# A fused attention and local-attention kernel on eight cores: its first loads in another order and on two queues, a mask's zeros written on chip, products that only keep TensorE at work, and new instruction lists for every engine

## The chip, the cores and the metric

One Trainium2 chip, eight cores. Each core runs the same program on one of the eight sequences of the batch; nothing passes between cores. The metric is device time in microseconds of the slowest core, a median over runs. Times inside an execution come from the hardware profiler and count from the first instruction of the core that is looked at; the page is of core 6, which took longest.

## The reference

`x` is (8, 1024, 256) in float32. Three stages follow each other on every sequence.

```python
# 1: causal attention with one head of 64, then residual and norm
q, k, v = x @ wq + bq, x @ wk + bk, x @ wv + bv
z = softmax(q @ k.T / 8 + triu(-1e11, 1)) @ v @ wo + bo
x1 = norm(x + z)
# 2: two layers, each: shift of half of the columns by one token,
#    8 heads of 64, l2-normed q and k, rotary tables with a decay,
#    attention over a window of 128 and the one before it
h = shift(x1); q, k, v = split(h @ wqkv)
q, k = rotary(l2norm(q) * qs, l2norm(k) * ks)
x = x + local_attention(q, k, v) @ wo
h = layernorm(shift(x)) * g + b
a, g = split(h @ w1 + b1)
x = x + (a * gelu(g)) @ w2 + b2
# 3: the residual of the whole block and a last norm
out = norm(x1 + x)
```

## The kernel before

**Stages.** A sequence is eight windows of 128 tokens. The first attention is written per window `j` (0 to 7). The two layers are sixteen tiles `T(g)`: `g` 0 to 7 are the windows of layer 0, 8 to 15 those of layer 1. The feed-forward part works on pairs of tiles `Q(n)`. Products of the layers are three passes over operands that are split in a high and a low part (`three_pass`, L156 to L158); every weight that is loaded is split by `weights_high` (ScalarE, L824) and `weights_low` (GpSimd or VectorE, L818).

**Order.** There is no loop in the program of an engine: `order_on_sync`, `order_on_gpsimd`, `order_on_scalar`, `order_on_vector` and `order_on_tensor` each write out, one call after another, the whole list of their engine. An engine runs its list in that order, and waits in front of an instruction until its semaphores are there. So an operation that waits holds up everything behind it in its own list, the DMA issues of the SyncE queue included.

**The start.** SyncE issues all loads. In the list of before the first is the q part of the layers' weights (512 KB), then the first half of `x` (`load_x(0)` and `load_x(1)`, two windows each), `load_wqk` (two transfers, the weights and `bqk`), `load_ident`, `load_bvo`, `load_x(3)`, `load_wo` (two), the k part of the weights, `load_cmask` (128 rows of 1024 floats, of which all but the last 128 columns are zero), `load_wv`, `load_x(2)`, the v part, `load_tables` (the rotary table `rope_tab` of 1 MB and two scales, each spread over all partitions), `load_shared` (the window mask, the biases and `b2`), the layers' `wo`, and then `load_weights("w1", 0, 1)`, which first waits on SyncE:

```python
            elif name == "w1":
                sp.wait_ge(a_qk, 2)
                sp.wait_ge(a_v, 2)
                sp.wait_ge(s_tab, NW)
```

`a_v` reaches 2 when TensorE has done `project_v(1)` of the first attention, `s_tab` reaches 8 when GpSimd has scaled the eighth rotary table (`rope_table(7)`). The buffer of `w1` lies over buffers of the first attention, which is why it waits.

TensorE begins with `turn_x(0)` (L393, waits for `ident` and for `x`), `turn_x(1)`, then `project_qk(0)` (L403, waits for ScalarE's `x_out`), `project_v(0)` (L414, waits for `wv`), `scores(0)` (L427 and L428, which wait until ScalarE and VectorE have split q and k: `k_high` L294, `q_high` L288, `q_low` L323, `k_low` L330). From there each window goes through least and exponential, a turn of the probabilities, `values`, `output` (L454), then on VectorE `y_sum`, `statistics`, `variance` and, after GpSimd's `inverse_std` (L268), `normed` (L381). `normed(0)` gives the rows that the layers' `turn_x(T(0))` (L1130) reads, and after `x_high` and `x_low` the first layer begins with `project_k(T(0))` (L156).

GpSimd scales the rotary tables (`rope_table`, L275, which waits for all three transfers of `load_tables`), adds a bias to `x` (`x_plus_bo`, L264), gives the inverse deviations, and in the layers `k_sum` (L739), `inverse_norms` (L730), `k_scaled` (L745), `q_sum` (L735) and `normalise` (L752), on which the turns of the probabilities wait. `least_of(T(0), 0)` on VectorE (L1015) is the first that waits for `load_shared`.

## Time and profile before

| | us |
|---|---|
| median of 3 runs | 378.96 (378.84 to 387.89) |
| the profiled execution | 381.05 |
| its span on core 6 | 379.3 |
| spans of the eight cores | 371.3 to 379.3 |
| TensorE busy, of the span | 340.5 (90%) |
| VectorE, ScalarE, GpSimd busy | 294.0, 284.0, 269.4 |

The profiled execution is 1.75 us longer than the span of its slowest core, and 2.09 us over the median of the three runs. Busy time of TensorE is modelled at its ends, and its records show a granted clock; how long a product of a given shape takes is a second view of the same clock.

### The profile page before, as it was taken

To read this page: it belongs to the slowest core of one execution; us is meant where nothing else is said; L and a number is where in the kernel's file an instruction comes from. 1 tells how busy PE (TensorE), PEld (TensorE's weight loads), DVE (VectorE), ACT (ScalarE), POOL (GpSimd) and SP (SyncE) were. 2 spreads that over 40 slices of the span, in tenths; PEclk is the share of its full clock that TensorE was granted. 3 is DMA by queue.
4 is the path that set the end of the run, shared out by engine and by line. 5 is a ranking of instruction groups with operands and counts; after the bars stand their busy time and mean duration, and the time that the engine had idled before them with its cause. 6 is when DMAs were issued, how large, how long until landed. Compare 5 with 4: busy or idle time off the path is not lost.

```text
span 379.3 us, 8281 instructions; the slowest of 8 cores (371.3 to 379.3 us)
## 1 busy us (share of the span) xinstructions
PE 340.5 (90%) x2724; PEld 293.8 (77%) x2724; DVE 294.0 (78%) x824; ACT 284.0 (75%) x666; POOL 269.4 (71%) x282
## 2 busy tenths in 40 slices
PE   0689799999899999899899999999999989998974
PEld 0276587787777897798799889888888789998873
DVE  0145999999999998879868996986987896857553
ACT  2335458989668999899668999999999879853340
POOL 0113999998788999987953968799997976811332
PEclk9999999999999999999989999999999999999986
DMA  7980013032113125200011001024220201001001
GB/s 139 276 208 18 3 36 98 2 105 67 33 30 92 28 81 152 64 9 2 6 37 58 2 3 28 3 83 139 40 79 8 61 1 36 10 22 35 16 14 41
DMA packets 13246, 20.50 MB, mean 54 GB/s; under 512 B 2466, under 2 KB 7956, under 8 KB 13076
## 3 DMA queue, kind: packets, MB, share of 16 engines
q1 hardware_dynamic: 13204, 19.98, 19.5%
q8 instruction: 22, 0.36, 0.4%
q14 instruction: 20, 0.16, 0.1%
HBM read 13.68 MB, written 1.05 MB: 39 GB/s over the span
## 4 chain that ended last, share of the span: by engine, by line
PE 28%; DVE 10%; ACT 6%; issue 5%; POOL 1%; DVEq 1%; DMA 1%; SPq 0%; POOLq 0%; ACTq 0%
PE p_pair L156 5%; PE p_pair L158 4%; PE p_pair L157 4%; PE p_mixed L156 3%; PE p_mixed L157 3%; PE p_mixed L158 3%; PE p_values L1201 2%; DVE gT_l L1087 2%; ACT prob L862 1%; DVE prob L1015 1%; PE p_turn L1182 1%; PE p_turn L1189 1%; ACT pT_mixed L884 1%; DMA x_mid_and_shifted<-x_mid_and_shifted 1%; DVE h_norm L1057 1%
## 5 line engine op out<-in xcount | busy, mean ns | idle before, releaser
L862 ACT ACTIVATE prob<-prob,least 128x256 f32<-128x256 f32 (+1 forms) x128 | 62.3, 489 | 8.7 <-DVE least L1015 8.2
L1015 DVE CUSTOM_DVE_ANT_0 prob<-p_pair,mask,inv_norm 128x256 f32<-128x256 f32 (+1 forms) x128 | 55.5, 456 | 8.2 <-PE p_pair L158 5.1
L730 POOL TENSOR_TENSOR inv_norm<-norm_clipped,minus_half 128x8 f32<-128x8 f32 x32 | 53.4, 1671 | 8.7 <-DVE norm_clipped L991 8.0
L156 PE MATMUL p_pair<-hT_h,w_h 128*128 128x256 f32 (+1 forms) x176 | 51.7, 294 | 4.4 <-DVE hT_l L1071 4.2
L157 PE MATMUL p_pair<-hT_l,w_h 128*128 128x256 f32 (+1 forms) x176 | 49.6, 282 | 0.0
L158 PE MATMUL p_pair<-hT_h,w_l 128*128 128x256 f32 (+1 forms) x176 | 49.6, 282 | 0.0
L156 PE MATMUL p_pair<-wqkv_h,xT_h 128*128 128x512 f32 x96 | 40.9, 426 | 2.8 <-DVE xT_l L942 1.8
L156 PEld LDWEIGHTS p_pair<-hT_h,w_h 128*128 128x128 f32 (+1 forms) x176 | 33.2, 189 | 6.4 <-DVE gated L1080 2.9
L157 PE MATMUL p_pair<-wqkv_l,xT_h 128*128 128x512 f32 x96 | 37.9, 395 | 0.0
L158 PE MATMUL p_pair<-wqkv_h,xT_l 128*128 128x512 f32 x96 | 37.7, 393 | 0.0
L157 PEld LDWEIGHTS p_pair<-hT_l,w_h 128*128 128x128 f32 (+1 forms) x176 | 33.2, 189 | 0.2
L158 PEld LDWEIGHTS p_pair<-hT_h,w_l 128*128 128x128 f32 (+1 forms) x176 | 33.2, 189 | 0.0
L764 POOL TENSOR_TENSOR mixed<-prob 128x256 f32<-128x256 f32 x28 | 21.0, 750 | 17.0 <-DVE rinv_second L1022 9.3
L1080 DVE SCALAR_TENSOR_TENSOR gated<-p_pair,columns,gelu 128x256 f32<-128x256 f32 (+1 forms) x48 | 22.8, 477 | 11.5 <-ACT gelu L907 9.8
L1087 DVE TENSOR_TENSOR gT_l<-gated,gT_h 128x256 fp32r<-128x256 f32 (+1 forms) x48 | 28.5, 601 | 2.1 <-ACT gT_h L923 1.6
L907 ACT ACTIVATE gelu<-p_pair,columns 128x256 f32<-128x256 f32 x40 | 18.8, 476 | 15.1 <-PE p_pair L158 11.8
L156 PE MATMUL p_mixed<-w_h,gT_h 128*128 128x256 f32 x80 | 25.2, 315 | 3.6 <-DVE gT_l L1087 2.9
L156 PE MATMUL p_pair<-kT_h,qT_h 64*128 64x256 f32 (+1 forms) x128 | 21.6, 325 | 3.5 <-DVE kT_l L1001 2.1
L862 ACT ACTIVATION_READ_ACCUMULATOR prob<-prob,least 128x1 f32 x128 | 24.5, 191 | 0.0
L923 ACT ACTIVATE gT_h<-gated 128x256 fp32r<-128x256 f32 (+1 forms) x48 | 19.4, 413 | 6.6 <-PE p_mixed L1245 3.2
L157 PE MATMUL p_mixed<-w_l,gT_h 128*128 128x256 f32 x80 | 24.3, 304 | 0.0
L158 PE MATMUL p_mixed<-w_h,gT_l 128*128 128x256 f32 x80 | 24.3, 304 | 0.0
(161 smaller groups left out, 1173.5 us busy)
## 6 DMA issues: line engine op xcount, KB each, us to landing
v_prev_first<-v_own_first SPq DMA_DIRECT2D x32, 128.0 KB, 2.4
wqkv_as_it_came<-in_w_all SPq DMA_DIRECT2D x6, 512.0 KB, 5.1
w_as_it_came<-in_w_all SPq DMA_DIRECT2D x4, 704.0 KB, 4.6
w_as_it_came<-in_w_all SPq DMA_DIRECT2D x2, 640.0 KB, 3.8
x_rows<-in_x SPq DMA_DIRECT2D x4, 256.0 KB, 8.5
rope_tab<-in_tab_base SPq DMA_DIRECT2D x1, 1024.0 KB, 9.6
wo_as_it_came<-in_w_all SPq DMA_DIRECT2D x2, 512.0 KB, 8.0
rope_tab<-in_tab_base SPq DMA_DIRECT2D x2, 512.0 KB, 3.5
```

The costliest lines, as they stand in the source:

```text
L156: pe.matmul(out, lh, rh, start=start, stop=False)
L157: pe.matmul(out, lh, rl, start=False, stop=False)
L158: return pe.matmul(out, ll, rh, start=False, stop=stop)
L730: pool.tensor_tensor(r[:, t.slot(2), heads], rt[:, heads], half[:, heads], ALU.pow).then_inc(pool_r[n], 1)
L764: pool.tensor_tensor(mixed[:, heads], prob[:, heads, P - own:P - own + D], prob[:, heads, own + D:own + P], ALU.add).then_inc(pool_mix, 1)
L862: act.activation(prob[:, h, cols], prob[:, h, cols], ACT.Exp, bias=least[:, h:h + 1], scale=-1.0, accum_out=rsum[:, h:h + 1]).then_inc(act ...
L907: act.activation(gel[:, n % 2], bank[:, 2 * P:4 * P], ACT.Gelu, bias=par_s[:, f.layer, col:col + 1]).then_inc(act_gelu, 1)
L923: act.activation(gT_h[0:rows, n], gt[0:rows, n % 3], ACT.Copy).then_inc(act_gT, 1)
L1015: dve.tensor_tensor_reduce(prob[:, h, cols], p_score[h % 2][:, c0 + cols.start:c0 + cols.stop], mask[:, a.slot(2), cols], r[:, a.slot(2), ...
L1080: dve.scalar_tensor_tensor(gt[0:rows, n % 3], p_wide[(n + 1) % 2][0:rows, 0:2 * P], par_s[0:rows, f.layer, col:col + 1], gel[0:rows, n % 2 ...
L1087: dve.tensor_tensor(gT_l[0:rows, n], gt[0:rows, n % 3], gT_h[0:rows, n].bitcast(F32), ALU.subtract).then_inc(dve_gT, 1)
L1201: ins = pe.matmul(p_val[half_ * D:(half_ + 1) * D, m * P:(m + 1) * P], values_[:, h * D:(h + 1) * D], probs[:, h], start=n == 0, stop=n == ...
```

## The change

It does five things.

1. `load_ident` and `load_wqk` move from SyncE's queue to the head of ScalarE's list. SyncE begins with `load_x(0)`, `load_x(1)`, `load_wv`, `load_cmask`, `load_bvo`; the weights of q, k and v come behind all of `x`.
2. Only the 128 columns of `cmask` that are not zero are loaded (64 KB for 512 KB); GpSimd writes the zeros of the other 896 (`zero_cmask`), and `least(1)` waits for that.
3. VectorE sets a 128x128 tile to zero as its first instruction, and TensorE multiplies it with itself 8, 6 and 4 times (`stay_busy(0)`, `(1)`, `(2)`), ahead of `turn_x(0)`, ahead of `turn_x(1)`, and ahead of `project_qk(0)`. The results are written to a bank that is overwritten later.
4. In SyncE's list `load_weights("w1", 0, 1)` now stands ahead of `load_shared` and of the layers' `wo`, and `load_weights("w1", 0, 0)` stands behind them, ahead of the first `copy_v`.
5. All five lists are written anew to their end. TensorE, ScalarE, VectorE and GpSimd do what they did, in an order that differs by a few places throughout; the last thirty or so calls of TensorE are as before. GpSimd's `weights_low("w1", 0, 0)` moves from behind `k_sum(T(4))` to the place ahead of `normalise(T(0), 0)`, and ScalarE's `weights_high("w1", 0, 0)` from behind `exponential(7)` to the place behind `exponential(T(0), 1)`.

```diff
+BUSY = (8, 6, 4)
...
+        def zero_cmask():
+            pool.memset(cm[:, 0:S - P], 0.0).then_inc(s_cm0, 1)
...
     def on_scalar(act):
+        def load_ident():
+            act.dma_start(ident[:], eye).then_inc(ident_in, 16)
+
+        def load_wqk():
+            act.dma_start(wqk_s[:], wqk).then_inc(w_in, 16)
+            act.dma_start(bqk_s[:], bqk).then_inc(w_in, 16)
...
     def on_vector(dve):
+        def zero():
+            dve.memset(zeros[:], 0.0).then_inc(s_zeros, 1)
...
     def on_tensor(pe):
+        def stay_busy(n):
+
+            if n == 0:
+                pe.wait_ge(s_zeros, 1)
+            for _ in range(BUSY[n]):
+                pe.matmul(py[:, 0:P], zeros[:], zeros[:], start=True, stop=True)
...
-            sp.dma_start(cm[:], cmask).then_inc(cm_in, 16)
+            sp.dma_start(cm[:, S - P:], cmask).then_inc(cm_in, 16)
```

The heads of the lists after the change, calls in order, a comma between them:

```
SyncE:   load_x(0), load_x(1), load_wv, load_cmask, load_bvo, first_row(T0), load_wo,
         load_x(2), load_x(3), weights k, q, v of layer 0, load_tables,
         w1 part 1, load_shared, wo, w1 part 0, copy_v(T0), shift_rows(T0), copy_v(T1)
GpSimd:  zero_corners, x_plus_bo(0), zero_start, zero_cmask, x_plus_bo(1 to 4),
         rope_table(0), inverse_std(0), rope_table(1 to 4), inverse_std(1),
         x_plus_bo(5), rope_table(5), x_plus_bo(6), rope_table(6), x_plus_bo(7),
         inverse_std(2), rope_table(7), k_sum(T0), inverse_norms(T0, 1), k_scaled(T0),
         inverse_norms(T0, 0), q_sum(T0), inverse_std(3), inverse_norms(T1, 1),
         k_sum(T1), q_sum(T1), k_scaled(T1), inverse_norms(T1, 0),
         weights_low w1 part 0, normalise(T0, 0)
ScalarE: load_ident, load_wqk, x_out(0), x_out(1), k_high(0, 0), k_high(0, 1), q_high(0),
         exponential(0), exponential(1), weights_high q, ... v_out(T1), weights_high wo,
         exponential(T0, 0), exponential(T0, 1), weights_high w1 part 0, exponential(5)
TensorE: stay_busy(0), turn_x(0), stay_busy(1), turn_x(1), stay_busy(2), project_qk(0),
         project_v(0), scores(0), scores(1), ... project_qk(1), turn_x(T0), values(3),
         project_k(T0), turn_x(T1), project_q(T0), project_v(T0), output(3), scores(4),
         project_k(T1), project_v(1), turn_probs(4, 0), turn_k(T0), project_q(T1),
         turn_x(T2), turn_q(T0), turn_probs(4, 1), project_v(T1), scores(T0, 0)
```

For the same stretches before: GpSimd had `inverse_std(0)` and `(1)` behind `rope_table(0)` too, and `rope_table(7)` and `x_plus_bo(6)` behind `k_sum(T0)`; TensorE had `project_q(T1)`, `turn_probs(4, 0)` and `turn_q(T0)` ahead of `project_v(1)`.

## Rows read from the trace of the kernel before

**Rows 1.** Spans of three cores with their mean granted TensorE clock.

```profile
core 0: 374.8 us, clock 0.968
...
core 4: 373.4 us, clock 0.980
...
core 6: 379.3 us, clock 0.985
```

**Rows 2.** Stretches of core 6: busy us of PE, PEld, DVE, ACT, POOL; clock, DMA share, GB/s.

```profile
8.00:10.00 2.00, 0.00 (x0) 0.00 (x0) 0.00 (x0) 0.00 (x0) 0.00 (x0) 1.00 0.81 75
...
60.00:80.00 20.00, 19.33 (x145) 15.25 (x144) 19.21 (x63) 17.58 (x53) 19.40 (x20) 1.00 0.18 51
```

**Rows 3.** TensorE in order of time on core 6: start, us, products.

```profile
10.66 1.97 PE L393 MATMUL p_pair<-ident,x_rows 128*128 128x128 f32 x8 [10.66 <-DMA ident<-in_eye]
...
13.31 3.78 PE L403 MATMUL p_turn<-a_xT,a_wqk 128*128 128x512 f32 x4 [0.69 <-ACT a_xT L282]
...
19.86 3.65 PE L414 MATMUL p_values<-a_wv,a_xT 128*128 128x64 f32 x16 [2.77 <-DMA a_wv<-in_wv]
...
23.27 0.45 PE L427 MATMUL p_pair<-a_k_high_twice,a_q_high_low 128*128 128x128 f32 x1
...
37.10 1.88 PE L403 MATMUL p_turn<-a_xT,a_wqk 128*128 128x512 f32 x4
...
40.35 0.47 PE L156 MATMUL p_pair<-wqkv_h,xT_h 128*128 128x512 f32 x1 [1.37 <-DVE xT_l L942]
...
51.04 1.89 PE L414 MATMUL p_mixed<-a_wv,a_xT 128*128 128x64 f32 x16
```

**Rows 4.** GpSimd's k_sum(T(0)), L739, on cores 0, 4 and 6, in that order.

```profile
40.93 1.30 POOL L739 TENSOR_TENSOR k_cos<-k_cos,k_sin 128x512 f32<-128x512 f32 x1
...
42.70 1.28 POOL L739 TENSOR_TENSOR k_cos<-k_cos,k_sin 128x512 f32<-128x512 f32 x1
...
45.37 1.31 POOL L739 TENSOR_TENSOR k_cos<-k_cos,k_sin 128x512 f32<-128x512 f32 x1
```

**Rows 5.** DMA of the first 40 us, core 6: all packets, MB, share; one load, KB, us to landing.

```profile
q1 hardware_dynamic: 4080, 6.08, 62.1%
...
x_rows<-in_x SPq DMA_DIRECT2D x1, 256.0 KB, 6.1
```

**Rows 6.** SyncE issuing on core 6, in order of time.

```profile
1.24 0.97 SPq L219 DMA_DIRECT2D x_rows<-in_x  x2
...
3.24 0.43 SPq L223 DMA_DIRECT2D ident<-in_eye  x1
...
54.29 0.33 SPq L648 DMA_DIRECT2D w_as_it_came<-in_w_all  x1
```

**Rows 7.** VectorE on core 6: the last split of q and k, and normed(0).

```profile
19.42 1.54 DVE L330 SCALAR_TENSOR_TENSOR a_k_low_twice<-p_turn,a_bqk,a_k_high_twice 64x512 fp32r<-64x512 f32 x2
...
34.64 0.38 DVE L381 TENSOR_SCALAR x_rows<-x_rows,a_mean_var,a_rstd 128x256 f32<-128x256 f32 x1
```

**Rows 8.** GpSimd on core 6 in order of time.

```profile
26.93 0.73 POOL L275 TENSOR_TENSOR rope_tab<-rope_tab,a_tab_scale 128x256 f32<-128x256 f32 x1 [11.33 <-DMA tab_scale<-in_tab_scale]
...
35.16 0.56 POOL L268 TENSOR_TENSOR a_rstd<-a_var_eps,a_half 128x1 f32<-128x1 f32 x1 [1.80 <-DVE a_var_eps L377]
...
37.12 5.51 POOL L275 TENSOR_TENSOR rope_tab<-rope_tab,a_tab_scale 128x256 f32<-128x256 f32 x5
...
62.19 1.04 POOL L752 TENSOR_TENSOR prob<-prob,rinv 128x512 f32<-128x512 f32 x1
```

**Rows 9.** The splits of w1, core 6: duration min/median/max in ns, first and last start.

```profile
L824 ACT ACTIVATE w_h<-w_as_it_came x2: 1377/1377/1377, 89.4 to 94.6; 128x1408 fp32r<-128x1408 f32 x2
L818 POOL TENSOR_TENSOR w_l<-w_as_it_came,w_h x1: 3205/3205/3205, 94.5 to 94.5; 128x1408 fp32r<-128x1408 f32 x1
```

**Rows 10.** DMA between 48 and 60 us, core 6: packets, MB, share of 16 engines.

```profile
q1 hardware_dynamic: 460, 1.24, 37.1%
```

**Rows 11.** One stretch of core 6: clock, DMA share, GB/s.

```profile
59.00:60.00 1.00, 1.00 0.83 207
```

More of the change, by code:

```diff
@@ L275, in rope_table @@
             pool.tensor_tensor(to, to, tsc0[:], ALU.mult).then_inc(s_tab, 1)
-        return calls(x_plus_bo, inverse_std, rope_table)
+        return calls(zero_cmask, x_plus_bo, inverse_std, rope_table)
     def on_scalar(act):
+        def load_ident():
[3 more added lines that the diff above has]
+            act.dma_start(bqk_s[:], bqk).then_inc(w_in, 16)
         def x_out(n):
@@ L454, in output @@
             pe.matmul(py[:, 0:E], zT[0:rows, j % 2], wo_s[0:rows], start=True, stop=True).then_inc(p_y, 1)
-        return calls(turn_x, project_qk, project_v, scores, turn_probs, values, output)
+        return calls(stay_busy, turn_x, project_qk, project_v, scores, turn_probs, values, output)
     read = namedtuple("Read", "xT_done qh_done ql_done kh_done kl_done v_done pT_done s_low zT_done y_done")(
@@ L1346, in order_on_gpsimd @@
     T = Tile
+    t.zero_corners()
     a.x_plus_bo(0)
+    t.zero_start()
+    a.zero_cmask()
     a.x_plus_bo(1)
+    a.x_plus_bo(2)
+    a.x_plus_bo(3)
+    a.x_plus_bo(4)
     a.rope_table(0)
-    a.x_plus_bo(2)
     a.inverse_std(0)
-    a.inverse_std(1)
-    a.x_plus_bo(3)
-    t.zero_start()
-    a.x_plus_bo(4)
     a.rope_table(1)
@@ L2292, in order_on_vector @@
     t.gated(Q(0), 5)
+    t.least_of(T(7), 0)
+    t.least_of(T(7), 1)
+    t.least_of(T(7), 2)
+    t.least_of(T(7), 3)
+    t.statistics(T(4))
+    t.statistics(T(5))
     t.gated_low(Q(0), 4)
[L2294 removed]
     t.gated_low(Q(0), 5)
[L2296 removed]
+    t.normed(T(4))
+    t.gated(Q(1), 0)
+    t.x_new(T(0))
+    t.gated(Q(1), 1)
+    t.normed(T(5))
+    t.x_low(T(8))
     t.inverse_sums(T(7), 0)
[L2298 removed]
     t.least_of(T(7), 4)
[L2300 to L2301 removed]
+    t.h_affine(Q(2))
```

1781 lines of the change are left out of this document (885 added, 896 removed).

## The prediction, made before the change was run

> **What bounds the kernel now.** I read the page first: TensorE is busy for 90% of the span, more than any other engine, and what it lacks lies in the first 30 us and the last 20; in the middle it is nearly solid, 19.33 of the 20 us from 60 to 80 [rows 2]. So there are a start, a long dense middle and a tail. The change writes all lists anew but names only the start, so the question is what a start that is shorter by some microseconds is worth at the end.
>
> The cores answer that, since they run one program and differ in their starts. GpSimd's `k_sum(T(0))`, the first rotary sum of the layers, begins at 40.93 us on core 0, 42.70 on core 4 and 45.37 on core 6 [rows 4]; their spans are 374.8, 373.4 and 379.3 us [rows 1]. From that point to the end it is 333.9, 330.7 and 333.9 us. Starts that lie 4.4 us apart leave rests that agree within 3.2 us, in no order of the starts. So what the start saves is kept to the end, give or take 1.6 us.
>
> What makes the start long? In the first 40 us 6.08 MB arrive and take 62.1% of the time of all DMA engines [rows 5], which is 24.8 us: from the third microsecond to about the 29th they are full, also where small packets bring only 75 GB/s (a share of 0.81 [rows 2]). TensorE in order of time shows its first product at 10.66 us, held by `ident`, which was issued at 3.24 us behind the q weights and half of `x` [rows 3, 6]. `project_v(0)` waits until 19.86 us for `wv`, and `scores(0)` stands behind it until 23.27 [rows 3]. Then comes a chain through all engines to `normed(0)` at 34.64 and `project_k(T(0))` at 40.35 [rows 3, 7].
>
> Within the start the products are slow as well. Four products of 128x512 take 3.78 us at 13.31 us and 1.88 us at 37.10; sixteen of 128x64 take 3.65 us at 19.86 and 1.89 at 51.04 [rows 3]. That is the lower of the clock's two levels (1.2 GHz) at first and the upper (2.4 GHz) later, though the column of the granted clock says 1.00 from the start on [rows 2]; I trust the durations. On this core the first came after idling until 10.66 us, the last after dense work.
>
> **The change, part by part.**
>
> *First loads.* `x_rows` (256 KB) behind the 512 KB of the q weights took 6.1 us from its issue at 1.24, so landed at 7.3 [rows 5, 6]. Now two quarters of `x`, `ident` and the first weights are 704 KB together, less than those 768 KB, so all of it is there by about 7.3 us, and the first quarter at about 4.7 (between 3 and 6). Moving three issues to ScalarE takes some 0.43 us each off SyncE's queue [rows 6], 1.3 us of issuing; ScalarE has nothing else to do then.
>
> The Trainium skill has a rule against expecting more of it: its page "DMA: Bandwidth & Descriptors", section "Issuing engines are not separate DMA queues", says that loads from several engines share the same 16 DMA engines and that only issue time is saved. By that rule the second queue is worth at most those 1.3 us and the order of the bytes does the rest; if the queues' bytes did not compete, `ident` would be there before 4 us. The full DMA share speaks for the rule, and my sum gives the second queue nothing of its own.
>
> *Filler.* It begins at about 1.1 us, after a memset. A filler product is 128 columns: the nearest rows give 0.23 us (3.65/16, but with 64 columns) and 0.24 us (3.78/4/4, a quarter of the 512 columns); with its own weight load I take up to 0.43 us as the other end, which is the time of one isolated small product, 0.45 [rows 3]. Eight cost 1.9 to 3.4 us and end by 4.5 us, hidden by the wait for `x`. The other ten are in the way: 2.3 to 4.3 us at the lower level, half at the upper. I take 1.7 us. In return the next products may run at the upper level: 1.88 for 3.78 us and 1.89 for 3.65.
>
> *To the first scores.* `turn_x(1)` is done at about 7.2, `x_out` at 7.8, and with the last filler `project_qk(0)` starts at about 8.5 (between 7.4 and 11) and ends at 10.4 (at the lower level 12.3). The splits of q and k took from 17.09 to 20.96, 3.9 us [rows 3, 7], so `scores(0)` starts at 14.3, with both ends 13 to 18.5; `project_v(0)` fits beside the splits, because `wv` now lies third in the queue. Before: 23.27. Nine microseconds are gained there.
>
> *What is late next: the rotary tables.* From `scores(0)` to `normed(0)` it was 34.64 - 23.27 = 11.4 us [rows 3, 7], at the lower level mostly; from 14.3 that gives 25.7. But GpSimd's list has `rope_table(0)` ahead of `inverse_std(0)`, and that one waits for the last table. It began at 26.93 us [rows 8], by which time nearly all of the 6.08 MB but wo were under way. Ahead of or beside the tables there are now 0.45 MB less (the zeros of `cmask`), 2.0 us at the mean of 6.08 MB in 27 us, and `load_shared` (0.4 MB) no longer interleaves, up to 1.8 us, of which I take half: the tables are there at 24.1 (22.5 to 25.5). Then 0.73 and 0.56 us [rows 8], and `normed(0)` starts at 25.4. Both ways give the same, and `project_k(T(0))` some 1.6 us behind: 27.4 for 40.35. The wait has changed its owner, from TensorE's clock and `wv` to the tables.
>
> *GpSimd to `k_sum(T(0))`.* It must do all eight tables (0.73 each alone; five took 5.51 us in company, so 6.6 together), three `x_plus_bo` (0.73) and three `inverse_std` (0.56) [rows 8]: 10.4 us from 24.1, so 34.5 (33 to 36.5) for 45.37. With the rest of 333.9 us that is a span of 368.4. `rope_table(7)` and `x_plus_bo(6)` lay behind `k_sum` before and lie ahead of it now, 1.5 us less for an engine that is busy for 19.40 of the 20 us from 60 to 80 [rows 2]. That gives 366.9. Its zeros (`zero_corners`, `zero_cmask`) fall into idle time: GpSimd had nothing before the bias arrived.
>
> *The new wait: w1.* SyncE's list has `load_weights("w1", 0, 1)`, which waits for `project_v(1)`, ahead of `load_shared`, wo and the other half of w1. So queued behind that wait are 0.7 + 0.4 + 0.5 + 0.7 = 2.3 MB, and waiting for them are `least_of(T(0), 0)` on VectorE (mask), ScalarE's `weights_high` of wo ahead of `exponential(T(0), 0)`, its `weights_high` of w1 part 0 two calls further, and GpSimd's `weights_low` of it ahead of `normalise(T(0), 0)`. `project_v(1)` ended at 52.9, 12.6 us after `project_k(T(0))` began [rows 3]; now three calls are no longer ahead of it, so it ends at about 39 (37 to 40.5). In the trace 1.24 MB went from an issue at 54.3 (first bytes at about 55.2) to 59.9, in whose last microsecond the engines still had a share of 0.83: 4.7 us, 264 GB/s [rows 6, 10, 11]. 2.3 MB take 8.8 us by that rate and up to 12 by the start's mean (6.08 MB in some 27 us), with 1 us before the first byte: w1 is there at 49 to 52, say 50. `weights_high` 1.38 us, then `weights_low` 3.2 [rows 9]: `normalise(T(0), 0)` at 54.6 for 62.19 [rows 8]. Without the wait GpSimd would come to `weights_low` at 34.5 + 16.8 - 1.5 = 49.8, so it stands 1.6 us (0 to 5). The mask comes at about 45.5, when VectorE wants it.
>
> From `normalise(T(0), 0)` the rest was 379.3 - 62.19 = 317.1 us. If GpSimd binds, the 3.2 us of `weights_low` are off it: 54.6 + 313.9 = 368.5. If TensorE binds, they are not: 54.6 + 317.1 = 371.7. TensorE is 19.33 and GpSimd 19.40 of 20 us busy [rows 2], so I take the middle, 370.2.
>
> *The rest of the lists.* Same operations, places changed by a few. TensorE's work does not shrink, and it waits seldom. I give this nothing, and 3 us either way for the range.
>
> **Sum.** Span 379.3 to 370.2, that is 9.1 us. Profiled execution 381.05 - 9.1 = 371.95; less the 2.09 by which the median of the runs lies below it: 369.9. The measurement can tell about 2%, 7.6 us, from no change, so the line is 371.4.
>
> **The rivals.**
>
> *The late loads are hidden.* Then GpSimd never waits for w1 and its work moved forward is all repaid: 366.9 + 1.75 - 2.09 = 366.6. For it: the estimate of the wait is 1.6 us out of 50. Against it: four users on three engines stand in the queue. The Trainium skill's "DMA: Bandwidth & Descriptors", "Anatomy of one DMA", has a load at 2.0 us plus its bytes at 436 GB/s (measured for another issuing path); by that estimate w1 would be there 7.3 us after 39, before GpSimd wants it. The rows' 264 GB/s disagree for this chip with all cores loading. Chance 0.2.
>
> *The clock stays down.* Before, TensorE worked in 4 us bursts from 10.66 us and its products were still slow at 20 us [rows 3]; 18 small products with gaps may do no more. Then the ten fillers cost 4.3 us, qk(0) and v(0) 3.7 more, `scores(0)` is at 18.5, `normed(0)` at 29.9 instead of 25.4: 4.5 us later, 374.4. Chance 0.15.
>
> *The new lists lose in the middle* what the start gains in part: 375 at a loss of five. Nothing in the trace speaks for or against it. Chance 0.1.
>
> *Slower: the queue behind w1 jams.* If the 2.3 MB go at the rate of the worst stretch, 75 GB/s [rows 2], they take 31 us. `weights_low` then ends later than 65.4 (62.19 and the 3.2 us that are repaid) once w1 lands later than 60.8, 22 us after its wait; from there on the change costs more than it brings. The landing is then at 71, 10 us beyond: 389. Chance 0.04.
>
> *It does nothing:* another transfer holds the first scores as before and the time stays at 379. For it only that the DMA engines are full in both. Chance 0.03.
>
> My forecast has the remaining 0.48. The single likeliest time is 369.9. Faster by over 2% are nearly all of the first rival and four fifths of the forecast, with a little of the others 0.6; within 2% 0.36; slower 0.04. The range goes from 364.5 (hidden loads, lists 2 us better) to 377 (clock down and lists 2.5 us worse).
>
> **What would show it.** Right: first transposes before 6 us; `scores(0)` near 14; `rope_table(0)` waiting for a table at about 24 and `inverse_std(0)` right behind; `k_sum(T(0))` at 34 to 35 on all cores, nearly alike; SyncE standing before the first w1 load until about 39, and GpSimd idle for some 2 us before its `weights_low`, released by ScalarE and that by a DMA; the rest from `normalise(T(0), 0)` at 314 to 317 us. Wrong: products of 128x512 in `project_qk(0)` still at 3.8 us for four; a mask or w1 that comes ten microseconds after it is wanted; waits of TensorE between 60 and 340 us that were not there.

## The result, and the profile after

The changed kernel takes 380.25 us, the median of 20 runs; the kernel before takes 378.73 in 20 runs beside it. The ratio is 1.0039, with a 95% interval of 1.0023 to 1.0056: no gain, and by 1.5 us a loss. The forecast was 369.9 with a range up to 377.0, so it was wrong, and the range did not hold the time. The profiled execution takes 380.60 us, its slowest core (core 1) 378.8. A few executions of either kernel fall in a slower state of the chip; ratios and spreads below are taken without them.

The spans of three cores, with their granted clock, answer to [rows 1]. They are as long as before.

```profile
core 0: 370.6 us, clock 0.962
core 1: 378.8 us, clock 0.953
...
core 6: 377.9 us, clock 0.957
```

Yet the first part of the start does what it was meant to. TensorE in order of time on core 1 (start, us, products, in brackets the idle time before them), against [rows 3]:

```profile
1.06 3.78 PE L403 MATMUL p_mixed<-a_zeros 128*128 128x128 f32 x16 [1.06 <-DVE a_zeros L319]
4.76 0.84 PE L411 MATMUL p_pair<-ident,x_rows 128*128 128x128 f32 x4
...
8.12 1.94 PE L421 MATMUL p_turn<-a_xT,a_wqk 128*128 128x512 f32 x4
9.89 1.89 PE L432 MATMUL p_values<-a_wv,a_xT 128*128 128x64 f32 x16
13.90 0.33 PE L445 MATMUL p_pair<-a_k_high_twice,a_q_high_low 128*128 128x128 f32 x1 [2.11 <-DVE a_q_high_low L332]
...
16.59 0.63 PE L452 MATMUL p_turn<-ident,a_prob 128*128 128x128 f32 x2
21.02 0.66 PE L463 MATMUL p_values<-a_pT,a_v 128*64 128x128 f32 x2 [3.80 <-issue]
...
33.16 0.47 PE L157 MATMUL p_pair<-wqkv_h,xT_h 128*128 128x512 f32 x1 [0.44 <-DVE xT_l L960]
```

The first transposes are at 4.76 us (before 10.66), the first scores at 13.90 (before 23.27 on core 6, 21.5 by the median of the cores). A count in these rows is of records, and a plain float32 product leaves two of them, a transpose one: the eight products of `stay_busy(0)` are the x16 at 1.06 us. The four records of 128x512 take 1.94 us and not 3.78, the sixteen of 128x64 1.89 and not 3.65: these products run at the clock's upper level (2.4 GHz), and e4 below shows that they owe it to the filler. Then comes a gap that was not there before: TensorE stands for 3.8 us ahead of the first `values`. "Issue" names no releaser, so one reads the engine that writes `a_pT`, its left operand. ScalarE of the same core, in order of time:

```profile
15.24 0.51 ACT L305 ACTIVATE a_prob<-a_prob,a_low 128x256 f32<-128x256 f32 x1
...
19.70 1.06 ACT L842 ACTIVATE wqkv_h<-wqkv_as_it_came 128x1024 fp32r<-128x1024 f32 x1 [3.85 <-DMA wqkv_as_it_came<-in_w_all]
20.66 0.26 ACT L312 ACTIVATE a_pT<-p_turn 128x128 f32<-128x128 f32 x1
...
55.04 1.06 ACT L842 ACTIVATE wo_h<-wo_as_it_came 128x1024 fp32r<-128x1024 f32 x1 [4.91 <-DMA wo_as_it_came<-in_w_all]
...
57.90 1.38 ACT L842 ACTIVATE w_h<-w_as_it_came 128x1408 fp32r<-128x1408 f32 x1 [1.03 <-DMA w_as_it_came<-in_w_all]
```

ScalarE waits 3.85 us for a load of weights. It is `weights_high("q", 0, 0)`, which stands in its list behind `exponential(1)` and ahead of `probs_out(0, 0)`, the copy for which `values(0)` waits. The q weights used to be the first load of all and are now the twelfth transfer of SyncE's list, behind the k weights; they land at 19.7 us (18.2 to 19.7 by the core, waits of 1.7 to 4.05 us). What the clock does there shows best beside e9 (below), where the q split stands later and this wait is all but gone. Core 1, first of the changed kernel, then of e9:

```profile
16.00:17.00 1.00, 1.00 (x4) 0.52 (x3) 0.38 (x4) 0.00 (x0) 0.00 (x0) 0.50 0.98 324
21.00:28.00 7.00, 6.98 (x27) 4.59 (x28) 3.28 (x10) 4.02 (x9) 1.99 (x3) 0.50 0.13 50
```

```profile
16.00:17.00 1.00, 1.00 (x4) 0.54 (x3) 0.57 (x4) 0.89 (x3) 0.00 (x0) 0.50 1.10 307
21.00:28.00 7.00, 4.29 (x18) 2.10 (x20) 4.91 (x12) 3.44 (x6) 2.82 (x5) 1.00 0.32 67
```

The clock had fallen to its lower level (a granted 0.50) in both by 16 us, ahead of TensorE's gap in the changed kernel (17.2 us) and behind the 2.11 us for which TensorE waited for the splits ahead of `scores(0)`. In e9 it is up again before 18 us; with the gap it stays down until 29.

The same pattern of late weights comes again at 50 us, with the layers' `wo` and `w1`. GpSimd shows what both are worth at its milestones ([rows 4, 8] before):

```profile
24.16 0.72 POOL L274 TENSOR_TENSOR rope_tab<-rope_tab,a_tab_scale 128x256 f32<-128x256 f32 x1 [0.39 <-DMA tab_scale<-in_tab_scale]
27.70 0.55 POOL L267 TENSOR_TENSOR a_rstd<-a_var_eps,a_half 128x1 f32<-128x1 f32 x1 [2.81 <-DVE a_var_eps L388]
...
38.22 1.29 POOL L757 TENSOR_TENSOR k_cos<-k_cos,k_sin 128x512 f32<-128x512 f32 x1
...
59.36 3.20 POOL L836 TENSOR_TENSOR w_l<-w_as_it_came,w_h 128x1408 fp32r<-128x1408 f32 x1 [2.54 <-ACT w_h L842]
62.52 1.04 POOL L770 TENSOR_TENSOR prob<-prob,rinv 128x512 f32<-128x512 f32 x1
```

The tables are there at 24.16 us, to a tenth of what was forecast, but they are not what `inverse_std(0)` waits for: the variance of the first window comes 2.81 us behind them. `k_sum(T(0))` starts at 38.22 us and `normalise(T(0), 0)` at 62.52; on the eight cores of before that one was at 56.2 to 62.2, now it is at 60.3 to 62.5. Everything that the start gained is gone by then. The issues on SyncE, against [rows 6], and the first user of the mask on VectorE:

```profile
44.38 0.33 SPq L666 DMA_DIRECT2D w_as_it_came<-in_w_all  x1
...
46.64 0.43 SPq L666 DMA_DIRECT2D wo_as_it_came<-in_w_all  x1
47.18 0.36 SPq L666 DMA_DIRECT2D w_as_it_came<-in_w_all  x1
```

```profile
53.78 0.35 DVE L1033 CUSTOM_DVE_ANT_0 prob<-p_pair,mask,inv_norm 128x128 f32<-128x128 f32 x1 [3.48 <-DMA b_rows<-in_b]
```

Mask, biases, `wo` and the second part of w1 stand in SyncE's list behind the load that waits for `project_v(1)`, which ends at 44.4 us here. VectorE (3.5 us), ScalarE (4.9 and 1.0) and GpSimd (2.5) wait for them one after another. What TensorE loses by that is seen in stretches. These from 40 to 120 us are of core 2, one of the two that lose most (busy us of PE, PEld, DVE, ACT, POOL, then the clock, DMA share, GB/s), first before the change, then after it:

```profile
40.00:60.00 20.00, 18.93 (x123) 14.94 (x121) 19.38 (x57) 11.60 (x28) 18.34 (x18) 1.00 0.22 64
...
80.00:120.00 40.00, 37.09 (x317) 30.43 (x315) 37.51 (x111) 31.32 (x82) 33.86 (x32) 1.00 0.18 52
```

```profile
40.00:60.00 20.00, 15.85 (x113) 13.10 (x111) 14.21 (x47) 10.07 (x22) 13.73 (x11) 1.00 0.44 140
60.00:80.00 20.00, 18.04 (x134) 14.81 (x135) 18.58 (x57) 18.39 (x51) 17.68 (x16) 0.91 0.01 2
80.00:120.00 40.00, 39.39 (x359) 32.90 (x358) 36.85 (x121) 32.97 (x92) 37.45 (x37) 1.00 0.24 65
```

After, 3.1 us of work are missing between 40 and 60 us and 1.3 between 60 and 80 (19.32 before), and 2.3 are won from 80 to 120, where the split of w1 on GpSimd no longer lies (e12 tests that). Over the whole 80 us TensorE is idle on this core for 6.72 us, against 4.66 before; on the eight cores it is 3.6 to 7.0 after and 4.6 to 5.1 before.

### The profile page after: what moved, and what is told of

Same layout as the page of the kernel before. It is cut to its first block, busy times and chain, and to the rows that moved or that the text cites. A ratio compares the mean times of both kernels' runs of the same rounds, so it can differ in the third digit from the quotient of the medians.

```text
span 378.8 us, 8351 instructions; the slowest of 8 cores (370.6 to 378.8 us)
## 1 busy us (share of the span) xinstructions
PE 343.8 (91%) x2760; PEld 299.8 (79%) x2760; DVE 284.5 (75%) x825; ACT 279.2 (74%) x662; POOL 269.5 (71%) x283
## 3 DMA queue, kind: packets, MB, share of 16 engines
q1 hardware_dynamic: 12772, 19.32, 18.3%
## 4 chain that ended last, share of the span: by engine, by line
PE 56%; ACT 16%; DVE 10%; issue 10%; DMA 5%; SPq 1%; DVEq 1%; POOL 0%; ACTq 0%; POOLq 0%
PE p_pair L157 9%; PE p_pair L158 8%; PE p_pair L159 8%; PE p_values L1219 5%; ACT prob L880 4%; PE p_mixed L157 4%; PE p_mixed L158 3%; PE p_mixed L159 3%; DMA w_as_it_came<-in_w_all 3%; PE p_turn L1200 2%; DMA v_prev_first<-v_own_first 2%; PE p_mixed L403 2%; PE p_values L463 1%; ACT pT_mixed L902 1%; PE p_turn L452 1%
## 5 line engine op out<-in xcount | busy, mean ns | idle before, releaser
L880 ACT ACTIVATE prob<-prob,least 128x256 f32<-128x256 f32 (+1 forms) x128 | 62.5, 492 | 7.3 <-DVE least L1033 6.8
L157 PE MATMUL p_pair<-hT_h,w_h 128*128 128x256 f32 (+1 forms) x176 | 52.9, 300 | 3.8 <-DVE hT_l L1089 3.6
L159 PE MATMUL p_pair<-hT_h,w_l 128*128 128x256 f32 (+1 forms) x176 | 50.8, 289 | 0.0
L158 PE MATMUL p_pair<-hT_l,w_h 128*128 128x256 f32 (+1 forms) x176 | 50.8, 288 | 0.0
L157 PE MATMUL p_pair<-wqkv_h,xT_h 128*128 128x512 f32 x96 | 41.9, 436 | 2.0 <-DVE k_sin L995 1.1
L159 PE MATMUL p_pair<-wqkv_h,xT_l 128*128 128x512 f32 x96 | 38.2, 398 | 0.0
L157 PEld LDWEIGHTS p_pair<-hT_h,w_h 128*128 128x128 f32 (+1 forms) x176 | 34.3, 195 | 4.8 <-issue 4.2
L158 PEld LDWEIGHTS p_pair<-hT_l,w_h 128*128 128x128 f32 (+1 forms) x176 | 34.4, 196 | 0.0
L159 PEld LDWEIGHTS p_pair<-hT_h,w_l 128*128 128x128 f32 (+1 forms) x176 | 34.4, 196 | 0.0
L1105 DVE TENSOR_TENSOR gT_l<-gated,gT_h 128x256 fp32r<-128x256 f32 (+1 forms) x48 | 25.2, 539 | 5.4 <-ACT gT_h L941 5.3
L1219 PE MATMUL p_values<-pT_straight,v_own_first 128*64 128x128 f32 x224 | 23.3, 285 | 2.8 <-DMA v_prev_first<-v_own_first 2.7
L856 ACT ACTIVATE squares<-p_pair 128x512 f32<-128x512 f32 x32 | 18.9, 594 | 8.9 <-PE p_pair L159 8.8
```

The lines of the kernel that those rows point to most:

```text
L157: pe.matmul(out, lh, rh, start=start, stop=False)
L158: pe.matmul(out, lh, rl, start=False, stop=False)
L159: return pe.matmul(out, ll, rh, start=False, stop=stop)
L856: act.activation(sq[:, n * H:(n + 1) * H], p_wide[1 - n][:].rearrange("p (h d) -> p h d", h=H), ACT.Square).then_inc(act_sq[n], 1)
L880: act.activation(prob[:, h, cols], prob[:, h, cols], ACT.Exp, bias=least[:, h:h + 1], scale=-1.0, accum_out=rsum[:, h:h + 1]).then_inc(act ...
L1105: dve.tensor_tensor(gT_l[0:rows, n], gt[0:rows, n % 3], gT_h[0:rows, n].bitcast(F32), ALU.subtract).then_inc(dve_gT, 1)
```

## The experiments

My theory (A) was that weights that come late, and stand ahead of urgent work in a list, give back what the start gains. The rivals: the filler costs what it brings; the new lists lose in the middle; the rotary tables set the start whatever the weights do. Fifteen kernels were run, each in 4 to 12 executions. Ratios are to the kernel before on the same chip (medians of before 378.81 to 379.21 us), with 95% intervals. First times, as medians over the eight cores of one profiled execution in us (`k_sum` and `norm` are `k_sum(T(0))` and `normalise(T(0), 0)`, "rest" goes from `norm` to the core's end):

| kernel | time | ratio (interval) | scores(0) | k_sum | norm | rest |
|---|---|---|---|---|---|---|
| before | 378.7 | 1 | 21.5 | 42.4 | 58.2 | 315.8 |
| changed | 380.25 | 1.0039 (1.0023 to 1.0056) | 13.8 | 37.5 | 61.8 | 313.4 |
| e1 q first | 378.19 | 0.9978 (0.9956 to 1.0000) | 14.3 | 34.4 | 57.8 | 311.8 |
| e2 shared ahead | 374.33 | 0.9868 (0.9807 to 0.9930) | 14.1 | 37.3 | 56.5 | 312.8 |
| e3 order of need | 372.59 | 0.9828 (0.9788 to 0.9868) | 14.0 | 36.8 | 55.6 | 311.9 |
| e4 no filler | 379.04 | 0.9997 (0.9971 to 1.0024) | 15.3 | 37.1 | 59.6 | 313.7 |
| e5 old lists | 375.53 | 0.9907 (0.9885 to 0.9930) | 14.4 | 37.5 | 54.6 | 316.2 |
| e6 before, filler | 380.72 | 1.0047 (1.0020 to 1.0074) | 21.4 | 41.3 | 57.0 | 318.3 |
| e7 tables alone | 372.95 | 0.9839 (0.9818 to 0.9860) | 14.1 | 35.1 | 54.2 | 311.3 |
| e8 deviation ahead | 372.84 | 0.9828 (0.9789 to 0.9866) | 14.4 | 36.0 | 54.6 | 312.0 |
| e9 q split later | 377.93 | 0.9968 (0.9946 to 0.9990) | 14.2 | 35.3 | 58.4 | 313.1 |
| e10 e3 with e9's | 373.64 | 0.9852 (0.9819 to 0.9884) | 14.7 | 36.9 | 55.4 | 312.5 |
| e11 e3, no filler | 374.86 | 0.9896 (0.9861 to 0.9931) | 15.7 | 36.6 | 55.0 | 311.9 |
| e12 e3, w1 low later | 377.36 | 0.9935 (0.9902 to 0.9968) | 14.3 | 37.5 | 55.0 | 317.9 |
| e13 e3, v copy ahead | 375.59 | 0.9878 (0.9829 to 0.9927) | 14.3 | 36.8 | 55.6 | 315.9 |
| e14 e3, v copy between | 372.19 | 0.9786 (0.9740 to 0.9832) | 14.1 | 37.6 | 56.0 | 310.8 |
| e15 changed, v copy ahead | 381.78 | 1.0059 (1.0026 to 1.0092) | 14.1 | 37.5 | 60.8 | 315.1 |

**The late weights (e1, e2, e3).** e1 puts the q weights back ahead of the k weights in SyncE's list:

```diff
-    t.load_weights("k", 0, 0)
     t.load_weights("q", 0, 0)
+    t.load_weights("k", 0, 0)
```

> The changed kernel with one edit: the q part of the layers' weights is loaded ahead of the k part (the changed kernel loads k first, while ScalarE's list asks for q first, in front of the first turned probabilities, and stands there for 3.85 us on core 1). Theory A (the start's gain is given back at waits for weights): that wait shrinks by about 4 us, TensorE idles less, k_sum(T(0)) comes 2 to 4 us earlier than 38.2 us, and because w1's wait moves with it the time falls by 2 to 4 us against the changed kernel, to 376 to 378 us. Theory B (the loss lies in the middle of the new lists): the start is shorter by as much, but the time stays within 1 us of 380.

The wait of ScalarE for q shrinks to between nothing and 1.3 us. The row of core 1:

```profile
16.80 1.06 ACT L842 ACTIVATE wqkv_h<-wqkv_as_it_came 128x1024 fp32r<-128x1024 f32 x1 [0.44 <-DMA wqkv_as_it_came<-in_w_all]
```

`k_sum(T(0))` comes 3.1 us earlier and `normalise(T(0), 0)` 4 us. The time falls by 2.3 us by the two ratios, to the upper edge of what was expected: `wo` still holds ScalarE for 3.0 to 6.0 us at 50 us.

e2 leaves q where it is and takes `load_shared` and `wo` out of the queue behind the w1 wait:

```diff
-    t.load_weights("w1", 0, 1)
     a.load_shared()
     t.load_weights("wo", 0, 0)
+    t.load_weights("w1", 0, 1)
     t.load_weights("w1", 0, 0)
```

> The changed kernel with one edit: SyncE loads the mask, the biases and the layers' wo ahead of the first part of w1, as before, so that they no longer stand behind the wait for project_v(1). Theory A: the waits for b2 (3.5 us on VectorE) and for wo (4.9 us on ScalarE) go, w1 arrives 3 us earlier, normalise(T(0), 0) comes 3 to 5 us earlier than 62.5 us, the time falls by 3 to 5 us to 375 to 377. The price is that these 0.9 MB compete with the rotary tables, up to 2 us. Theory B: the waits go and the time stays at 379 to 381.

The waits for mask, biases and `wo` are gone, 0.2 to 1.7 us for w1 are left, and the time is 6.5 us below the changed kernel's by the two ratios, more than was expected. e3 does both, and loads part 0 of w1, which is used first, ahead of part 1:

```diff
-    t.load_weights("k", 0, 0)
     t.load_weights("q", 0, 0)
+    t.load_weights("k", 0, 0)
...
-    t.load_weights("w1", 0, 1)
     a.load_shared()
     t.load_weights("wo", 0, 0)
     t.load_weights("w1", 0, 0)
+    t.load_weights("w1", 0, 1)
```

> Both edits, and the half of w1 that ScalarE asks for first (part 0) loaded ahead of part 1. Theory A: both gains add up and w1 is there when it is wanted: 370 to 374 us, near what the prediction gave for the change itself. Theory B: 378 or more, with no wait for weights left in the first 60 us.

No wait for `wo` or w1 is left, and the ratio of 0.9828 does not overlap that of the changed kernel, nor 1. Nothing but the order of six load calls on one queue makes this difference of 2.1%, 8 us. The same stretches of core 2:

```profile
40.00:60.00 20.00, 19.80 (x143) 16.32 (x142) 19.85 (x67) 17.16 (x43) 19.31 (x16) 1.00 0.26 86
60.00:80.00 20.00, 19.84 (x175) 16.29 (x173) 18.84 (x59) 19.22 (x55) 19.02 (x17) 1.00 0.08 19
80.00:120.00 40.00, 39.39 (x343) 33.09 (x341) 37.74 (x126) 32.95 (x85) 37.42 (x40) 1.00 0.23 64
```

TensorE is idle for 0.97 us in these 80, against 6.72 in the changed kernel and 4.66 before (1.0 to 2.5 us on the eight cores). e3 is 6.5 us below the kernel before, where the change was forecast to gain 9.1: so the order of the loads had taken most of the forecast gain, not all of it.

**The filler (e4, e6, e11).** e4 is the changed kernel without the eighteen products (`BUSY = (0, 0, 0)`).

> The changed kernel without its 18 filler products (nothing of the result hangs on them). If they raise the clock early: four products of 128x512 in project_qk(0) take 3.8 us instead of 1.94, project_v(0) 3.65 instead of 1.89, the scores come 1 to 4 us later; but since q's weights arrive at 19 us in either, the time moves by less than 1 us. If the fillers only cost: the scores come 1 to 2 us earlier.

```profile
7.61 3.78 PE L421 MATMUL p_turn<-a_xT,a_wqk 128*128 128x512 f32 x4 [0.69 <-ACT a_xT L288]
```

So the filler is what brings the upper clock level: 3.78 us again for these products, and the first scores 1.5 us later. At the end it brings nothing that can be told here (the intervals touch); the kernel without it is, if anything, 0.4% faster. e11 asks the same once the loads stand in the order of need, with the same edit on top of e3.

> Loads in the order of need, no filler products. In the changed kernel the fillers were worth nothing, which may be because the wait for q's weights came behind them. If they are worth something once that wait is short, this is 1 to 1.5 us above the same kernel with fillers (373.5 to 374 against 372.6), with scores(0) at 15 to 16 against 14; rival: the tables are late either way, and the time stays at 372.6.

374.86 against 372.59 looks like the 1 to 2 us that were expected, but the intervals overlap, and in the traces the first table is scaled within 0.7 us of it (median 26.4 us against 25.7) and `k_sum(T(0))` too (36.6 against 36.8). I leave open whether it is worth something there. e6 is the kernel before with filler and nothing else, 36 products ahead of `turn_x(0)` and 8 ahead of `project_v(0)`:

```diff
+BUSY = (36, 0, 8)
...
+    a.stay_busy(0)
     a.turn_x(0)
     a.turn_x(1)
     a.project_qk(0)
+    a.stay_busy(2)
     a.project_v(0)
```

> The kernel before with fillers alone: 36 products of zeros ahead of the first transpose (they should end at 9 to 11 us, about when ident lands) and 8 between project_qk(0) and project_v(0), while the wait for wv goes on. If the clock's level in the first 35 us is worth what the natural spread of the cores suggests (k_sum(T(0)) at 41 us on the cores that rise early, 45.4 on core 6), all cores come to 41 us or earlier and the slowest core falls from 379 to 374 to 376. If loads and not the clock set the start, the time stays at 378 to 380.

On core 5, its slowest:

```profile
1.06 10.28 PE L398 MATMUL p_mixed<-a_zeros 128*128 128x128 f32 x72 [1.06 <-DVE a_zeros L316]
...
12.94 1.98 PE L416 MATMUL p_turn<-a_xT,a_wqk 128*128 128x512 f32 x4 [0.74 <-ACT a_xT L285]
14.76 1.95 PE L398 MATMUL p_mixed<-a_zeros 128*128 128x128 f32 x16
19.55 3.65 PE L427 MATMUL p_values<-a_wv,a_xT 128*128 128x64 f32 x16 [2.83 <-DMA a_wv<-in_wv]
```

`project_qk(0)` is fast, but the filler itself delays it (12.94 us, 10.96 on this core before; 13.2 for 12.2 by the median of the cores), and after 2.8 us of waiting for `wv` the products are at the lower level again, at a granted clock of 0.50 from 20 to 30 us. So filler ahead of this wait did not carry the clock over it. `k_sum(T(0))` is 1.2 us earlier by the median even so, but the rest is 2.5 us longer and the time 0.5% above before, which neither case expected. Why the rest is longer stays open.

**The new lists, the start apart (e5, e12).** e5 has the whole new start (order of the first loads, ScalarE's queue, zeros on chip, filler), on the old lists. The q weights are behind all of `x`, and their splits stand beside those of k, behind the first windows.

```diff
 def order_on_scalar(act, a, t):
-    t.weights_high("q", 0, 0)
+    a.load_ident()
+    a.load_wqk()
...
+    t.weights_high("q", 0, 0)
```

> The new start (first loads, ScalarE's queue, zeros on chip, fillers) in front of the old lists: q, k, v behind all of x, the splits of q and k side by side where k's was, and from load_tables on every list as in the kernel before, so mask and wo ahead of the wait for w1, and the splits of w1 late. Theory A (late weights gave the start back): no engine waits for mask, wo or w1, so this keeps what the start gains, 370 to 374 us, no worse than the changed kernel with its loads in the order of need (372.6). Theory B (new lists are needed for the gain, or carry a loss of their own): B1, the old lists leave the gain unused, 377 or more; B2, the new lists lose in the middle, and this is 3 us or more below 372.6.

ScalarE waits 1.0 to 4.5 us for the layers' `wo` at 25 to 29 us there, since in the old list its split stands that early. It takes 375.53 us: the start alone is worth 0.9%, though `k_sum(T(0))` is no earlier than in the changed kernel. Its mask, `wo` and w1 are loaded in the old order, and `normalise(T(0), 0)` is at 54.6 us and not at 61.8. The rest is longer, 316.2 us against 311.9 in e3. A likely reason is what e12 tests. It is e3 with GpSimd's two `weights_low` of w1 of layer 0 back at their old places:

```diff
-    t.weights_low("w1", 0, 0)
     t.normalise(T(0), 0)
...
-    t.weights_low("w1", 0, 1)
     t.normalise(T(2), 0)
...
     a.inverse_std(5)
+    t.weights_low("w1", 0, 0)
...
     t.normalise(T(4), 0)
+    t.weights_low("w1", 0, 1)
```

> Loads in the order of need, but GpSimd's two weights_low of w1 stand where they stood before the change (behind k_sum(T(4)) and behind normalise(T(4), 0)). If the 3.2 us of one that were moved ahead of normalise(T(0), 0) are repaid later, as forecast, the time is 372.6 within 1 us, with normalise(T(0), 0) about 3 us earlier and the rest from there 3 us longer. Rival (TensorE sets the end from there on, so what GpSimd does early is lost): 3 us faster, 369.5.

Neither case holds. The time is 377.36, with an interval that does not overlap e3's; `normalise(T(0), 0)` comes 0.6 us earlier instead of 3 (it now waits for VectorE's `rinv`), and the rest is 6 us longer. The last stretch of core 2, and the first of the two splits in it:

```profile
80.00:120.00 40.00, 35.06 (x294) 29.43 (x291) 36.65 (x103) 28.16 (x74) 36.70 (x34) 0.93 0.23 64
```

```profile
86.18 3.20 POOL L836 TENSOR_TENSOR w_l<-w_as_it_came,w_h 128x1408 fp32r<-128x1408 f32 x1
```

In e3 this split runs at 51.6 us, in a stretch (40 to 60 us) in which GpSimd without it is busy for only 16.4 of 20 us. At 86 us it costs TensorE 4.3 us of 40 against e3, and 2.7 to 4.0 on the other cores. So having both splits of w1 early is worth 4.8 us of the median, once w1 is there in time.

**The tables (e7, e8, e9, e10).** Without the wait for q, what sets `k_sum(T(0))`? In e7 `load_shared` waits on SyncE for the landing of the tables, so that nothing shares their bandwidth; e8 is e7 with GpSimd's `inverse_std(0)` ahead of `rope_table(0)`.

```diff
         def load_shared():
+            sp.wait_ge(tab_in, 16 * (1 + DEPTH))
```

> The third experiment's kernel (q first; mask, biases, wo, then part 0 and part 1 of w1) with one wait added on SyncE: load_shared is issued only when the rotary tables have landed. In the third experiment the first scaled table came at 25 to 27 us on seven cores, against 23.3 to 24.6 in the changed kernel. If the tables' landing sets k_sum(T(0)), it moves forward by 1.5 to 2 us and so does the end: 370 to 371.5 us. The mask then lands at about 28 and wo at 31 us, long before they are wanted. If something else sets k_sum, nothing moves (372 to 373).

> The same as the one before with GpSimd's inverse_std(0) ahead of rope_table(0), so that the first layer's rows no longer stand behind the tables' landing. If that order holds project_k(T(0)), it comes up to 1 us earlier; k_sum(T(0)) needs all eight tables and should not move much: within 1 us of the one before. If inverse_std(0) is ready later than the tables, it delays the tables instead and the time grows by that much.

In e7 the first table is scaled 2.3 us earlier than in e3 and `k_sum(T(0))` 1.7 us earlier, by the medians of the cores: the tables' landing does set it. In e8 `inverse_std(0)` is ready only at 25.0 us and delays the first table by it (25.6 us, 23.3 in e7), the other case that was named; `k_sum(T(0))` is 0.8 us earlier than in e3. The times are e3's in both (372.95 and 372.84 against 372.59), so the expected 370 to 371.5 did not come. e9 is the changed kernel with its loads as they are, and only the place of the q split in two lists changed; e10 is the same on top of e3.

```diff
 def order_on_scalar(act, a, t):
     a.exponential(1)
-    t.weights_high("q", 0, 0)
     a.probs_out(0, 0)
...
     a.probs_out(2, 0)
+    t.weights_high("q", 0, 0)
```

> The changed kernel with its loads as they are; only ScalarE's weights_high of q stands behind probs_out(2, 0) instead of behind exponential(1), and VectorE's weights_low of q directly ahead of that of k. Theory A (late weights stop the lists): the idle time of TensorE of 3 us or so from 17 us on is gone, outputs of the first windows come 2 to 3 us earlier; but project_q(T(0)) needs both q splits, so half of it may come back; k_sum(T(0)) at 35 to 37; w1 and wo are still late, as they wait for project_v(1), so normalise(T(0), 0) at 59 to 61 and the time 1 to 3 us below the changed kernel. Rival (the tables set k_sum whatever the weights do): k_sum stays at 37 to 38 and the time at 380 us.

> Loads in the order of need (q before k, shared and wo ahead of w1, w1 part 0 before part 1) and the q splits of the run before this one. Theory A: what was left of the wait for q's weights (about 1 us) is gone too, k_sum(T(0)) at 34 to 36, time 371 to 372.5. Rival: the tables set k_sum, and the time stays at 372.6.

e9 confirms the q wait from the other side: without any load moved, `k_sum(T(0))` comes 2.2 us earlier, `project_k(T(0))` at 29.08 us on core 1 for 33.16, and the time falls to 377.93. In e10 no wait for weights is left, and the tables do bind, as I had forecast for the changed kernel. GpSimd of core 1:

```profile
26.45 0.80 POOL L274 TENSOR_TENSOR rope_tab<-rope_tab,a_tab_scale 128x256 f32<-128x256 f32 x1 [5.46 <-DMA tab_scale<-in_tab_scale]
...
36.74 1.26 POOL L757 TENSOR_TENSOR k_cos<-k_cos,k_sin 128x512 f32<-128x512 f32 x1
```

From the first table to `k_sum(T(0))` it is 10.3 us, where the sum in the prediction was 10.4. But the tables land later than in the changed kernel (2.3 us on this core, 2.9 by the medians), where `load_shared` and `wo` now follow them without a wait; e7, which puts a wait between them, takes 2.3 us of that back in e3's order. The expected gain over e3 did not come: 373.64, no different from 372.59.

**The spread of the cores (e13, e14, e15).** The metric is the slowest of eight cores. Over all executions that enter the ratios, the mean core takes 374.7 us before (standard deviation of all cores 1.9) and 373.0 after (3.8). So the mean core did gain 1.7 us, and the slowest lost 0.9 (377.3 to 378.2): it stood 2.6 us above the mean and now stands 5.2 above it. With the old lists the deviation is 2.0 (e5) and 2.3 (e6), with the new ones 2.8 to 3.9 in all kernels. The waits of TensorE between 240 and 270 us show one that is longer with the new lists; core 2 of the changed kernel:

```profile
PE p_values L1219 <- DMA v_prev_first<-v_own_first: 3.6, 1, 3.6
```

It is 1.2 to 3.6 us on every core of the changed kernel and of e3; before it is 0.7 and 1.0 us on two cores, and in e5 it is absent. `copy_v(T(10))` stands in SyncE's list behind both loads of w1 of layer 1. e13 puts it, with `first_row(T(10))`, ahead of both on top of e3; e14 between them; e15 is the changed kernel with e13's edit.

```diff
-    t.load_weights("w1", 1, 0)
-    t.load_weights("w1", 1, 1)
     t.copy_v(T(10))
     t.first_row(T(10))
+    t.load_weights("w1", 1, 0)
+    t.load_weights("w1", 1, 1)
```

> Loads of the start in the order of need, and in SyncE's list copy_v(T(10)) and first_row(T(10)) ahead of the two loads of w1 of layer 1 (1.4 MB) instead of behind them. In the traces with the new lists TensorE waits 1.2 to 3.6 us for this copy at about 256 to 260 us, by the core, and with the old lists it doesn't wait there. Theory (this queue is a part of what the new lists cost, and of their spread between cores): that wait is gone or under 0.5 us on all cores, the spread of the cores falls from 3.2 us (standard deviation over all executions) towards the 2.0 of the old lists, the mean of the cores falls by 1.5 to 2 us and the time to 370 to 371.5. Rival (something else is late right behind it, as ScalarE or w1 itself): the wait goes and the time stays at 372.6.

> As the run before, but the first of the two loads of w1 of layer 1 stays ahead of the copy and only the second (0.7 MB) goes behind it, which is the order of the old list. Theory: half of the bytes ahead, so a wait of 0 to 1.5 us is left at about 256 us; time 370.5 to 372. Rival: as before, 372.6.

> The changed kernel with nothing but copy_v(T(10)) and first_row(T(10)) ahead of the two loads of w1 of layer 1. Theory: worth the same here, 1.5 to 2 us on the mean of the cores and up to 3.5 on those that end last, so 377 to 378.5 against 380.25; the waits for weights in the first 60 us stay as they are. Rival: 380 as before.

In e13 the copy is in time, and ScalarE stands for w1 instead, with TensorE behind it. The wait of TensorE from 240 to 270 us on core 4, and ScalarE's:

```profile
PE p_pair L157 <- ACT v_own_first L875: 5.0, 1, 5.0
```

```profile
254.17 1.38 ACT L842 ACTIVATE w_h<-w_as_it_came 128x1408 fp32r<-128x1408 f32 x1 [4.92 <-DMA w_as_it_came<-in_w_all]
```

A wait of 1.2 to 3.6 us was replaced by one of 3.4 to 5.3, and e13 and e15 are 3.0 and 1.5 us above the kernels they are built on by their medians. The intervals of those ratios overlap, but the mean cores are longer too, by 3.7 and 2.6 us. Neither run gained what was expected, and the rival fits better: something else is late right behind, and later than the copy was. e14 has at most 0.3 us of such waits on seven cores and 1.3 us on one, and the lowest time of all, 372.19 (ratio 0.9786, 0.9740 to 0.9832), 2.1% below before. Against e3 that is no difference this measurement can tell. Its deviation is 2.8 us against 3.2, so the wait explains at most a part of the spread.

## Why the prediction was wrong

Its terms, on core 1, the slowest of the profiled execution:

| step | forecast | measured |
|---|---|---|
| first transposes | before 6 | 4.8 |
| `scores(0)` | 14.3 | 13.9 |
| `rope_table(0)` | 24.1 | 24.2 |
| `project_k(T(0))` | 27.4 | 33.2 |
| `k_sum(T(0))` | 34.5 | 38.2 |
| w1 wait on SyncE ends | 39 | 44.4 |
| w1 part 0 landed | 50 | 57.9 |
| `normalise(T(0), 0)` | 54.6 | 62.5 |
| from there to the end of the span | 315.6 | 316.3 |
| end to median of the runs | -0.3 | 1.5 |

**The step that failed first** is the one from `scores(0)` to `project_k(T(0))`, "The wait has changed its owner, from TensorE's clock and `wv` to the tables". The tables came when forecast, but the wait had gone to the q weights, on ScalarE. I listed that they load behind `x` and k, and priced the bytes ahead of `x` and ahead of the tables, but never asked when q itself lands and who stands behind its first user, although the head of ScalarE's list showed it: `weights_high q` directly behind `exponential(1)`. The wait costs 3.8 us of idle time on core 1, and the clock stays low through it and until 29 us. `normed(0)` starts at 30.35 us there and not at 25.4, which is 5.0 of the 5.8 us by which `project_k(T(0))` is late; the other 0.8 is the way from `normed(0)` to `project_k(T(0))`, 2.8 us where the sum had 2.0 (2.6 to 2.7 by the median in e1, e9 and e10 too). e9, nearly without the wait, has `project_k(T(0))` at 29.08 on this core, so the wait accounts for 4.1 of the 5.8 us and 1.7 were sized too small apart from it. e1 and e9 show the wait from both sides.

**The second** is "The new wait: w1", whose place, users and order were right and whose size was not. Its start is 5.4 us late, since it hangs on the first step, and the loads behind it take 13.5 us (44.4 to 57.9) where I took 11 from a range of 9.8 to 13 with the start. They are 2.5 MB and not 2.3, since `load_shared` is 0.54 MB and I had 0.4; that is 186 GB/s with the start. 5.4 + 2.5 = 7.9 us, all of the lateness of `normalise(T(0), 0)`; the 1.38 and 3.20 us of the two splits behind it were right. I had GpSimd stand for 1.6 us there and weighed nothing else; three engines stood for 1 to 5 us each and TensorE behind them, and e2 shows 6.5 us for it at the end. By weight this second step is the larger: putting q right alone (e1) gives 2.3 us, putting this queue right alone 6.5, both together (e3) 8.0.

The Trainium skill's estimate in "DMA: Bandwidth & Descriptors", "Anatomy of one DMA", would have had this landing 7.3 us after its wait ended, by fixed time plus 2.3 MB over the full rate. The trace disagrees by 6 us: between 44 and 58 us core 1 moved 200 GB/s at a DMA share of 0.62, with all eight cores loading. No run separates what of that is the other cores and what the order and size of the loads.

The other rule cited, in "Issuing engines are not separate DMA queues", fits the trace: `ident` on ScalarE's queue landed 3.7 us after its issue, at 4.4 us, and not before 4 as for queues whose bytes do not compete; `wv`, of the same 64 KB on SyncE's, took 4.3.

**A term that was mis-sized and hidden** is the filler. The sum counted one record for a product, but each leaves two, so the first eight took 3.5 to 3.8 us by the core and not 1.9 to 3.4, and the other ten 2.6 us at the upper level and not 1.7. The wait for `x` covered the first, and `scores(0)` still came at 13.9 for 14.3.

**The rest** came out at 316.3 for 315.6 on the slowest core, but that is in part luck. By the median of the cores it fell from 315.8 to 313.4. The split of w1 moved forward was repaid in full and more (e12: 4.8 us); against it stand the new wait near 256 us and the wider spread, whose shares these runs do not separate. The last 1.8 us are the distance from the span to the median, which I had taken over from one execution of before.

**The rivals.** Late loads hidden: wrong, they were the effect. Clock stays down: wrong in its form, as `project_qk(0)` and `project_v(0)` were fast; right in that the clock was down again by 16 us, and stayed down through the wait for q. The queue behind w1 jams: it was this mechanism, at 186 GB/s (2.5 MB in 13.5 us, estimated with its start) and not at 75, so it took all of the gain and little more; I gave it 0.04 because I priced it only at its worst rate. The new lists lose in the middle: in the mean no (e3's mean core takes 366.4 us, e5's 371.1), but the spread came with them. "It does nothing" gave the right time for the wrong reason: the first scores came 7.6 us earlier by the median of the cores.

**Still open:** why the cores of kernels with the new lists spread by 2.8 to 3.9 us. It is not a matter of one bad core, since core 1 took 378.8, 371.2 and 362.1 us in the first three executions. Longer cores have a lower mean granted clock (over the 144 core spans of the changed kernel the correlation is -0.78, 3.5 us for each 0.01; before it is -0.33). Waits of TensorE that name no releaser differ from core to core too, by up to 3 us between 120 and 340 us. Which comes first, such a wait or the clock, these runs don't tell.

## What to carry to other kernels

When a load is moved back in a queue, look up its first user in every engine's list and what stands behind that user, before pricing anything else; a split of weights that nobody needs yet stopped the most urgent copy of the start here. Work that is put into a faster start only counts if the next loads are there: a wait on a queue should stand behind every load that doesn't need it. And where a time is the slowest of several cores, compare their mean and their spread too, as a gain of 1.7 us in the mean was a loss in the metric.
